# Two transformer layers with experts: the first chunk's routing spread over the attention sequences

## The edit

The first chunk gets a routing of its own (steps FIRST), in which a number is a group counted from the start of sequence 7; sequences 7 to 14 are unrolled for it. It works in halves of 256 columns in the second half of PSUM bank PB, with scratch in the buffers of the spread weights. The statistics read the first two sequences only. The rounding of the down weights and their rests are done in ten stages, four in sequence 14, three in sequence 15, three behind. The first gate and up products stand among the last products of sequence 15. In the chunk loop the steps of PREP begin and end earlier, and four of VectorE's operations per chunk go to GpSimd (bias, tie mask and its addition, multiplication by the scores) and ScalarE (the 1 of the sigmoid).

```diff
-PREP = {"stats": 5, "variance": 5, "rstd": 5, "normalise": 7, "turn": 10, "low": 10, "logits": 13,
-        "exp": 13, "turn_exp": 14, "sigmoid": 14, "invert": 15, "pairs": 16, "fours": 17, "groups": 18,
-        "compare": 19, "ties": 20, "rank": 21, "reach": 22, "best": 23, "replace": 24, "replace_more": 25,
-        "chosen": 26, "sum": 27, "weights": 28, "turn_weights": 30}
+PREP = {"stats": 0, "variance": 1, "rstd": 1, "normalise": 3, "normalise_more": 5, "turn": 8, "low": 8, "logits": 11,
+        "exp": 11, "turn_exp": 12, "plus_one": 12, "invert": 13, "biased": 13, "pairs": 15, "fours": 15, "groups": 16,
+        "compare": 17, "ties": 17, "rank": 19, "reach": 19, "best": 20, "replace": 21, "replace_more": 22,
+        "chosen": 23, "masked": 23, "sum": 25, "weights": 26, "turn_weights": 28}
+EXPLICIT = 7
+FIRST = {"stats": 0, "variance": 1, "rstd": 1, "norm0": 3, "norm1": 4, "turn0": 5, "high0": 5, "low0": 5, "logits0": 7,
+         "exp0": 7, "turn_exp0": 8, "plus0": 8, "turn1": 9, "high1": 9, "invert0": 9, "low1": 9, "logits1": 11,
+         "exp1": 11, "turn_exp1": 12, "plus1": 12, "invert1": 13, "biased": 14, "pairs": 15, "fours": 16, "groups": 17,
+         "compare": 18, "ties": 19, "rank": 20, "reach": 21, "best": 22, "replace": 23, "replace_more": 24,
+         "chosen": 25, "masked": 26, "sum": 27, "weights": 28, "turn_weights": 29}
...
+def due(b, gr, step):
+    return isinstance(b, int) and 4 * (b - EXPLICIT) + gr == FIRST[step]
...
-        DOWN_STAGES = [(slice(0, P), slice(k * 128, min(k + STAGE_UNITS, PAIRS) * 128))
-                       for k in range(0, PAIRS, STAGE_UNITS)] + [(slice(0, FF), slice(PAIRS * 128, UNITS * 128))]
+        DOWN_STAGES = [(slice(0, P), slice(k * 128, n * 128)) for k, n in
+                       ((0, 3), (3, 6), (6, 9), (9, 12), (15, 20), (20, 25), (25, 30), (12, 15), (30, PAIRS))
+                       ] + [(slice(0, FF), slice(PAIRS * 128, UNITS * 128))]
...
@@ GpSimd @@
+            low_hidden(0, 0)
+            for k in range(7, len(DOWN_STAGES)):
+                down_rest(k)
+            rstd_chunk(1)
+            units(0, range(1, AHEAD), False)
@@ ScalarE, behind sequence 15 @@
+            u_copy(15, 2)
+            silu(0, 0)
+            u_copy(15, 3)
+            silu(0, 1)
+            high_hidden(0, 0)
+            silu(0, 2)
+            o_copy(15)
+            high_hidden(0, 1)
+            silu(0, 3)
+            high_hidden(0, 2)
+            act.wait_ge(o_mm, B)
+            for k in range(7, len(DOWN_STAGES)):
+                down_round(k)
...
@@ TensorE, behind sequence 15 @@
+            probs_values(15, 2, 1)
+            pe.wait_ge(gu_split, 3 * 3 + 2)
+            pe.wait_ge(f_rows, 2)
+            pe.wait_ge(s_max, 3 * GROUPS * B)
+            gate(0, 0).then_inc(e_gate, 1)
+            transpose_u(15, 2)
+            gate(0, 1).then_inc(e_gate, 1)
+            pe.wait_ge(prob, GROUPS * B)
+            up(0, 0)
+            probs_values(15, 3, 1)
+            up(0, 1)
+            transpose_u(15, 3)
+            pe.wait_ge(q_shift, GROUPS * B)
+            gate_up(0, 2)
+            pe.wait_ge(x3_done, B)
+            transpose_o(15, 1)
+            gate_up(0, 3)
+            project_o(15)
             pe.wait_ge(gu_split, 3 * B + 2)
+            gate_up(0, 4)
             pe.wait_ge(x3_done, B + 1)
-            gate_up(0, 0)
-            gate_up(0, 1)
-            turn_weights(0)
-            for u in range(2, AHEAD):
-                gate_up(0, u)
-            pe.wait_ge(wd_lo, len(DOWN_STAGES))
-            pe.wait_ge(wd_hi, len(DOWN_STAGES) + 1)
+            pe.wait_ge(o_norm, GROUPS * B)
@@ VectorE, behind sequence 15 @@
+            product(0, 0)
+            prepare(1, "stats")
+            normalise_o(15, 3, 1)
+            product(0, 1)
+            prepare(1, "variance")
+            product(0, 2)
+            add_o(15)
+            product(0, 3)
+            prepare(1, "normalise")
+            product(0, 4)
```

More of the change, by code:

```diff
@@ L234, in o_bank @@
         def o_bank(b):
-            return PS[:, (B - 1 - b) * 512:(B - 1 - b) * 512 + 256] if isinstance(b, int) and b >= B - 2 else PAS
+            return PAS
         GATE = [[bank[:, k * 512:(k + 1) * 512] for k in range(3)] for bank in (PS, PT)]
@@ L455, in sequence @@
                     causal_select(b, gr)
-                    if last and gr == 0:
-                        rstd_chunk(0)
                     if gr == 0:
@@ L461, in sequence @@
                         rest_experts(b * 512 + (gr - 1) * 256, 256)
+                    if due(b, gr, "rstd"):
+                        pool.wait_ge(f_var, 1)
+                        g.tensor_tensor(RSC, VAR, EPS4[:, :], ALU.add).then_inc(f_rs, 1)
+                        pool.wait_ge(f_rs, 1)
+                        g.tensor_tensor(RSC, RSC, EPST[:, 0:4], ALU.pow).then_inc(f_rstd, 1)
+                    if due(b, gr, "biased"):
+                        pool.wait_ge(f_sig, 2)
+                        g.tensor_tensor(tiles4(fsc), tiles4(fsig), BIAS[:, :].unsqueeze(1).broadcast_to([P, 4, NE]),
+                                        ALU.add).then_inc(f_sc, 1)
+                    if due(b, gr, "ties"):
+                        pool.wait_ge(f_cmp, 1)
+                        g.tensor_tensor(tiles4(ft2), tiles4(ft2), tri, ALU.mult).then_inc(f_tri, 1)
+                        pool.wait_ge(f_tri, 1)
+                        g.tensor_tensor(ft1, ft1, ft2, ALU.add).then_inc(f_tie, 1)
+                    if due(b, gr, "masked"):
+                        pool.wait_ge(f_pick, 1)
+                        g.tensor_tensor(ft1, ft1, fsig, ALU.mult).then_inc(f_mask, 1)
+                    if isinstance(b, int) and b == B - 2:
+                        down_rest(gr)
+                    if last and gr > 0:
+                        down_rest(gr + 3)
             for gr in range(3):
@@ L465, in _ @@
             sequence(0, False)
-            with pool.Fori(0, 7) as k:
+            pool.wait_ge(ld_bias, 16)
+            with pool.Fori(0, EXPLICIT // 2) as k:
                 sequence(2 * k + 1, False)
                 sequence(2 * k + 2, False)
+            for b in range(EXPLICIT, B - 1):
+                sequence(b, False)
             sequence(15, True)
@@ L495, in _, with biased, ties @@
-            for u in range(AHEAD, UNITS):
-                low_hidden(CHUNKS - 1, u)
+            def biased(c):
+                pool.wait_ge(g_sig, c)
+                g.tensor_tensor(tiles4(sc), tiles4(sig), BIAS[:, :].unsqueeze(1).broadcast_to([P, 4, NE]), ALU.add
+                                ).then_inc(g_sc, 1)
+            def ties(c):
+                pool.wait_ge(g_cmp, c)
+                g.tensor_tensor(tiles4(t2), tiles4(t2), tri, ALU.mult).then_inc(g_tri, 1)
+                pool.wait_ge(g_tri, c)
+                g.tensor_tensor(t1, t1, t2, ALU.add).then_inc(g_tie, 1)
@@ new lines, in masked_scores, with units @@
+            def masked_scores(c):
+                pool.wait_ge(g_pick, c)
+                g.tensor_tensor(t1, t1, sig, ALU.mult).then_inc(g_mask, 1)
+            def units(c, us, more):
+                for u in us:
+                    low_hidden(c, u)
+                    if more:
+                        if u == PREP["rstd"]:
+                            rstd_chunk(c + 1)
+                        if u == PREP["biased"]:
+                            biased(c + 1)
+                        if u == PREP["ties"]:
+                            ties(c + 1)
+                        if u == PREP["masked"]:
+                            masked_scores(c + 1)
@@ L499, in _ @@
+            low_hidden(0, 0)
[3 more added lines that the diff above has]
+            units(0, range(1, AHEAD), False)
+            with pool.Fori(0, CHUNKS - 2) as c:
+                units(c, range(AHEAD, UNITS), True)
+                units(c + 1, range(AHEAD), True)
+            units(CHUNKS - 2, range(AHEAD, UNITS), True)
+            units(CHUNKS - 1, range(UNITS), False)
         @block.scalar
@@ L594, in sequence, with down_round @@
                         values(b + 1, 1 - par)
-                    if gr == 2 and not first and not last:
+                    if gr == 2 and not first:
                         o_copy(b - 1)
                     if last and gr == 2:
-                        high_chunk(0)
+                        act.wait_ge(st_mm, GROUPS * b + 1)
+                        s.activation(YHI[:, 0:CHUNK], FH, ACT.Copy).then_inc(f_rows, 1)
                     if last and gr == 3:
-                        exp_logits(0)
+                        s.activation(YLO[:, 0:CHUNK], FL, ACT.Copy).then_inc(f_rows, 1)
                     exps(b, gr)
+                    if isinstance(b, int) and b == B - 2:
+                        down_round(gr)
+                    if last and gr > 0:
+                        down_round(gr + 3)
+            def down_round(k):
+                rows, cols = DOWN_STAGES[k]
```

(154 more changed lines are left out.)

229 lines of the change are left out of this document (164 added, 65 removed).

## The program it belongs to

```python
scores = sigmoid(x @ gate_w.T); sc = scores + gate_bias
group_scores = top_k(sc.reshape(T, 8, 8), 2)[0].sum(-1)
_, gidx = top_k(group_scores, 4)             # 4 of 8 groups
masked = where(expert in a chosen group, sc, -inf)
_, tidx = top_k(masked, 8)
tw = take_along_axis(scores, tidx); tw = 2.5 * tw / (tw.sum(-1) + 1e-20)
w_dense = zeros((T, 64)); w_dense[token, tidx] += tw
def body(acc, (wg, wu, wdn, cw)):            # over 64 experts
    return acc + cw[:, None] * ((silu(x @ wg) * (x @ wu)) @ wdn)
x = x + sum of body over experts + silu(x @ Ws_gate) * (x @ Ws_up) @ Ws_down
```

## The kernel as it stood

| what | before |
|---|---|
| median of three runs | 1034.81 us (1033.31 to 1035.13) |
| profiled execution, its own time | 1033.76 us |
| its span | 1032.0 us |
| TensorE busy | 951.3 us (92%) |
| VectorE busy | 818.0 us (79%) |
| GpSimd busy | 616.9 us (60%) |
| ScalarE busy | 559.6 us (54%) |
| mean granted TensorE clock | 0.979 |

### Its profile

How to read it: one execution, slowest core, us unless ns; L and a number is a source line. 1 busy time by engine, 2 the same in 40 slices (tenths; PEclk the granted TensorE clock), 3 DMA queues, 4 the chain that set the end, 5 groups by cost and what they waited for, 6 DMA issues and landing times.

```text
span 1032.0 us, 21636 instructions
## 1 busy us (share of the span) xinstructions
PE 951.3 (92%) x5624; PEld 740.4 (72%) x5624; DVE 818.0 (79%) x1838; ACT 559.6 (54%) x965; POOL 616.9 (60%) x727
## 2 busy tenths in 40 slices
PE   3786599999999999769999999999999999999997
PEld 2564477777777777558877878878778778778786
DVE  5886588888888888758968888788779689689664
ACT  0443266666665666356546546556555565465554
POOL 7220667676666676375665655665656566566665
PEclk9999699999999999879999999999999999999999
DMA  9000011111111111033343343343333334344541
GB/s 355 36 0 1 15 31 29 29 27 28 28 27 29 26 30 26 6 107 113 113 139 115 105 140 120 117 136 115 125 115 127 114 121 122 119 120 108 157 129 62
DMA packets 65005, 89.34 MB, mean 87 GB/s; under 512 B 13104, under 2 KB 31664, under 8 KB 64688
## 3 DMA queue, kind: packets, MB, share of 16 engines
q1 hardware_dynamic: 64944, 88.73, 27.9%
HBM read 77.15 MB, written 3.15 MB: 78 GB/s over the span
## 4 chain that ended last, share of the span: by engine, by line
PE 36%; POOL 22%; issue 18%; DVE 11%; DMA 4%; ACT 3%; SPq 3%; DVEq 1%; POOLq 1%; ACTq 0%
POOL PRY L481 5%; POOL PRX L481 5%; POOL HID L481 4%; POOL WL L481 4%; PE PS L883 3%; PE PT L906 3%; PE PB L921 3%; PE PT L908 2%; DMA CWB<-CWD 2%; SPq L326 2%; DVE BUF L1509 2%; PE PA L704 2%; DMA CWD<-VP 2%; PE PB L935 1%; PE PS L871 1%
## 5 line engine op out<-in xcount | busy, mean ns | idle before, releaser
L1509 DVE TENSOR_TENSOR BUF<-PS,CWB 128x512 f32<-128x512 f32 x256 | 175.5, 685 | 97.4 <-ACT PS L643 63.9
L643 ACT ACTIVATE PS<-PS 128x512 f32<-128x512 f32 x256 | 148.9, 582 | 57.8 <-PE PS L706 57.1
L1517 DVE TENSOR_TENSOR BUF<-BUF,PT 128x512 f32<-128x512 f32 x192 | 131.9, 687 | 10.3
L481 POOL TENSOR_TENSOR WL<-BUF,WH 128x512 fp32r<-128x512 f32 x64 | 82.9, 1295 | 86.2 <-ACT WH L653 86.0
L1292 DVE TENSOR_REDUCE MX<-PS 128x2 f32<-128x512 f32 (+1 forms) x192 | 128.3, 686 | 7.4 <-PE PS L872 5.0
L481 POOL TENSOR_TENSOR HID<-BUF,HID 128x512 fp32r<-128x512 f32 x64 | 83.1, 1299 | 65.5 <-ACT HID L653 65.0
L704 PE MATMUL PS<-YHI,GUH 128*128 (+1 forms) x264 | 105.5, 400 | 15.3 <-DVE BUF L1517 14.4
L579 ACT ACTIVATE BUF<-PT 128x1536 f32<-128x1536 f32 x64 | 93.0, 1453 | 31.9 <-PE PT L908 31.8
L481 POOL TENSOR_TENSOR PRY<-VP,PRY 128x512 fp32r<-128x512 f32 x64 | 83.6, 1306 | 38.8 <-ACT PRY L653 38.0
L705 PE MATMUL PS<-YLO,GUH 128*128 (+1 forms) x264 | 104.5, 396 | 0.0
L706 PE MATMUL PS<-YHI,GUL 128*128 (+1 forms) x264 | 104.1, 395 | 0.0
(11 more groups left out here) (291 smaller groups left out, 2508.2 us busy)
## 6 DMA issues: line engine op xcount, KB each, us to landing
CWB<-CWD SPq DMA_DIRECT2D x512, 128.0 KB, 2.8
YLO<-YHI SPq DMA_DIRECT2D x256, 32.0 KB, 1.8
GUW<-gu SPq DMA_DIRECT2D x1, 4224.0 KB, 16.4
WD<-wd SPq DMA_DIRECT2D x1, 2112.0 KB, 20.9
X<-x SPq DMA_DIRECT2D x4, 512.0 KB, 5.9
out<-X SPq DMA_DIRECT2D x8, 256.0 KB, 3.1
CWD<-VP SPq DMA_DIRECT2D x16, 64.0 KB, 2.1
W<-small SPq DMA_DIRECT2D x1, 960.0 KB, 7.8
```

The source lines that it names most:

```text
L481: g.tensor_tensor(PRL[u % 4], PRF[u % 4], PRH[u % 4], ALU.subtract).then_inc(e_lo, 1)
L643: s.activation(EG[u % 3], EG[u % 3], ACT.Silu).then_inc(e_silu, 1)
L1509: v.tensor_tensor(SIL[u % 2], EG[u % 3], CW[u % SLOTS], ALU.mult).then_inc(e_act, 1)
L1517: v.tensor_tensor(PRF[u % 4], SIL[u % 2], EU[u % 3], ALU.mult).then_inc(e_prod, 1)
```

## Expected

The prediction took TensorE to bound attention, then starve until the experts' steady state. A net 15 us there (20 less 5 in attention) plus 7 in the loop, 22 to 23 us, gave 1012 us, between 1004 and 1022.

## On the chip

Faster: a run takes 2.6% less time than it did.

The changed kernel takes 1007.5 us (median of 4 runs, 1006.93 to 1008.18) against 1034.97 us of the kernel before on the same chip: ratio 0.9738, 95% interval 0.9721 to 0.9755, or 27.5 us less.

A forecast was written before the change was run, and what follows sets the result against it.

The forecast's parts named there:

- Starvation: From the last sequence's stall to the first down product, TensorE's idle and low-clock time: about 20 us can go.
- GpSimd's three remaining stages of the split of the down weights: After attention GpSimd still splits three down stages; with handoffs this takes about 3 us off the 23 us.
- The price in attention: Sequences 7 to 14 take on the early routing: 2 us of TensorE work and 3 us lost to VectorE.
- The term of 3 us for VectorE: In attention VectorE gets some 14 us more work; its slack holds most but not all, another 3 us lost.
- The slack of 0.6 us a group: VectorE's spare time in each attention group, about 0.6 us, claimed to hold most of its added work.
- The loop: In the expert loop routing ends two units sooner, removing most of TensorE's 7.8 us of waits for products: 7 us.
- The rival: In attention a VectorE step stalls ten groups, about 3 us each: 30 us, about 1040 us; slower given chance 0.03.

## Looking back

### Why the predicted time came out right, and which steps missed

The main cause of the 27.5 us: TensorE no longer starves between attention and experts. By the two traces (25.5 us of span) this is worth 13.9 us net: from sequence 13's output product to the first down product 52.0 us became 29.2, less 5.2 us by which chunk 0 is longer, less 3.8 us by which attention is later. The second cause is a shorter chunk loop, 11.6 us: six chunks with a period of 71.0 instead of 72.9 us, and 0.6 us of the last. There the larger part comes from the next chunk's statistics and normalised rows, which no longer hold TensorE up, and only 2.7 us from the boundary of chunks, where the routing weights had come late.

- **Starvation, forecast at 20 us net of handoffs: measured 22.9 us to the first down product, 17.6 us after chunk 0's slower start.** The method held: idle and low-clock time in the stretch, less the work that stays. (The forecast counted 30.5 us of busy TensorE from 411.5 to 457.7 us; the window has 30.3.) It named GpSimd's three remaining stages of the split of the down weights as a loss, rightly: they stand ahead of the second unit's rest, TensorE stalls 2.28 us, and the clock falls. With these stages put behind the first five units chunk 0 took 71.9 us instead of 74.9, and the kernel 1004.9 us, 2.6 us less.
- **Which of the three moves brought it (routing early, most of the split early, the first expert products among attention's last): the forecast did not say.** With the experts put back behind the attention the kernel took 1016.5 us, 9.0 us more; with the split of the down weights put back behind it 1014.5 us, 7.0 us more; with both 1022.7 us, 15.2 us more. So the two costs nearly add up, and together they are as much as the whole net gain of the transition: the early routing alone shortens the way to the first down product by 8.3 us and loses 9.6 us in chunk 0 behind it. The split, which had run beside the first chunk's routing (GpSimd from 437.7 to 449.0 us, while VectorE's first product waited for its weights until 451.7), then stands in the open, and TensorE waits 5.0 and 4.6 us for it.
- **The price in attention, forecast at 5 us (2 of TensorE's own work, 3 of VectorE not keeping up): measured 2.6 us in the laden sequences. The term of 3 us for VectorE missed.** TensorE's own work there grew by 2.4 us (150.15 to 152.57 us busy), as forecast, and its idle time by 0.2. VectorE was busy 6.4 us more (129.96 to 136.39), and TensorE's waits for it between 225 and 400 us are 0.9 us in all, where they were 0.6. The slack of 0.6 us a group, from which the forecast had it, held nearly all of it. The other 1.1 us of the 3.8 lie ahead of the laden sequences, where kernels with the same code differ by up to 2.6 us; they cannot be told from that scatter.
- **The loop, forecast at 7 us from TensorE's waits for products: the step that failed.** The forecast took the 7.8 us that TensorE waits for products as the price of the routing weights, which came 3.30 us late. In the kernel before, these waits (0.9 to 1.6 us in each of six chunks) stand behind the next chunk's statistics and variance on VectorE, and not at the boundary of chunks, where the weights are late. After the change the statistics' waits are gone (1.56 us a chunk less), the turn of the normalised rows costs 0.8 us less, logits and exponentials 0.25, the boundary of chunks 0.45; but 1.3 us came anew behind VectorE's ranking of groups, so that TensorE's waits for products are still 6.9 us in all. That makes 1.75 us a chunk. This is read from the traces by place. Which edit of the loop brought which part (the statistics in pieces and earlier, four operations taken off VectorE, the routing's earlier end) was not separated by experiments. That the loop gained at least what was forecast (7 us, measured 11.6) is therefore luck: the gain was there, but mostly at other places and for another reason.
- **Late weights can cost more in another order.** With the routing's end put back two units in the changed kernel it took 1014.2 us, 6.7 us more, VectorE waited 3.33 us again, and TensorE waited 9.6 us in six chunks, for the copy of the chunk's sum, which ScalarE does in order behind its late roundings. So the changed loop needs the early end more than the old one would have gained by it (2.7 us). A likely reason is that the next chunk's statistics now stand among the late products; it was not tried alone.
- **The rival, stalls of about 3 us in ten groups of the attention, did not come.** But its mechanism is real: with the next chunk's normalisation moved to one unit ahead of its turn the kernel took 1046.2 us, because TensorE stalled up to 3.5 us in each chunk and then ran about 6 us at the low clock.

The sum came near (22 to 23 us forecast, 27.5 measured, inside the range) although two of its terms were wrong. By the spans, the way to the first down product and chunk 0 together brought 2.4 us less than the 20 forecast, attention cost 1.2 us less than 5, and the loop gave 4.6 us more than 7.

### What to carry to other kernels

When a chain of work at a change of stage is hidden elsewhere, look for what had been hidden under that chain: it becomes the next wait, and only moving it too pays. A row of waits says for whom an engine waited, not why that one was late: look up where in the loop the waits stand and what the releaser did just before. Here the waits for products read as late weights and stood behind the statistics. Lay the critical engine's unit starts before and after side by side; their differences add up to the period, which the rows of waits do not. In an in-order engine a late input is paid for where the queue behind it meets the critical engine, and how much depends on what else stands in that queue: weights late by the same 3.3 us cost 0.45 us a chunk in the old order of the loop and 2.6 in the new. Whatever moves a producer must keep its distance to the in-order consumer: one unit instead of three cost 5.8 us a chunk here.

### What the runs showed of the hardware that was not expected

A tiny operation of VectorE (4 elements a partition, 0.16 us) can take over 1 us when it starts beside a GpSimd tensor operation, and ends with it. In the kernel before, one operation of the variance does so in all six chunks of the loop (1.26 to 1.27 us), just ahead of the products that TensorE waits for. VectorE and GpSimd:

```profile
607.49 0.17 DVE L269 TENSOR_TENSOR LN<-LN 128x4 f32<-128x4 f32 x1
607.57 1.26 DVE L270 TENSOR_TENSOR LN<-LN 128x4 f32<-128x4 f32 x1
608.76 0.15 DVE L271 TENSOR_TENSOR LN<-LN 128x4 f32<-128x4 f32 x1
```

```profile
607.50 1.31 POOL L481 TENSOR_TENSOR HID<-BUF,HID 128x512 fp32r<-128x512 f32 x1 [2.95 <-ACT HID L653]
```

The second one ends at 608.83 us, GpSimd's at 608.81; a product that reads PSUM takes its 0.69 us beside GpSimd all the same. This is the lock that the Trainium skill states, "SBUF — State Buffer", Who interferes with whom: a VectorE operation with two SBUF inputs and a GpSimd one that reads SBUF block each other for a whole instruction. The trace agrees, and it shows the price for a routing made of small steps: each may cost up to a GpSimd operation, 1.3 us here, as at the ranking step after the change (1.46 us in the loop, ending 0.3 us after a GpSimd operation, where one of the same shape takes 0.42 us in the attention).
